# Turning x in 32 by 32 blocks on the vector engine instead of on TensorE, in a graph attention kernel

**Profiler page.** How to read it: one execution, slowest core, us unless ns; L and a number is a source line. 1 busy time by engine, 2 the same in 40 slices (tenths; PEclk the granted TensorE clock), 3 DMA queues, 4 the chain that set the end, 5 groups by cost and what they waited for, 6 DMA issues and landing times.

```text
span 1195.9 us, 20439 instructions
## 1 busy us (share of the span) xinstructions
PE 1178.8 (99%) x6329; PEld 1010.0 (84%) x6329; DVE 895.8 (75%) x1785; ACT 462.5 (39%) x770; POOL 483.3 (40%) x1016
## 2 busy tenths in 40 slices
PE   9999999999999999999999999999999999999995
PEld 8888888888888888888888888888888888888884
DVE  5567877777877777877777877777877777787777
ACT  4333334343334344334344234344334344334342
POOL 0134344444344444335444335434335434434432
PEclk9999999999999999999999999999999999999998
DMA  6111223221223221223231223221222231222111
GB/s 213 36 63 45 80 79 97 88 85 55 79 79 97 88 93 48 79 79 97 88 97 53 70 79 97 88 97 53 70 82 93 88 97 60 70 84 86 53 62 70
DMA packets 57326, 96.14 MB, mean 80 GB/s; under 512 B 14432, under 2 KB 14560, under 8 KB 57312
## 3 DMA queue, kind: packets, MB, share of 16 engines
q1 hardware_dynamic: 57312, 95.96, 24.8%
HBM read 62.19 MB, written 33.74 MB: 80 GB/s over the span
## 4 chain that ended last, share of the span: by engine, by line
PE 97%; DVE 2%; issue 1%; POOL 0%; ACT 0%; DVEq 0%; POOLq 0%
PE ring L294 44%; PE ring L320 10%; PE ring L322 10%; PE ring L321 9%; PE gram_ps L333 5%; PE gram_ps L334 5%; PE gram_ps L335 5%; PE xt_ps L301 5%; PE turn_ps L361 2%; PE ring L391 1%; PE gram_ps L294 0%; PE turn_ps L383 0%; DVE v_lo L645 0%; PE turn_ps L294 0%; DVE stats L842 0%
## 5 line engine op out<-in xcount | busy, mean ns | idle before, releaser
L645 DVE TENSOR_TENSOR t_lo<-ring,t_hi 128x512 fp32r<-128x512 f32 x256 | 173.3, 689 | 150.9 <-ACT t_hi L522 149.5
L294 PE MATMUL ring<-xt_hi,u_hi 128*128 128x512 f32 x640 | 249.4, 390 | 0.1
L294 PE MATMUL ring<-xt_hi,u_lo 128*128 128x512 f32 x640 | 249.1, 389 | 0.0
L294 PE MATMUL ring<-xt_lo,u_hi 128*128 128x512 f32 x640 | 249.0, 389 | 0.0
L522 ACT ACTIVATE t_hi<-ring 128x512 fp32r<-128x512 f32 x256 | 153.4, 599 | 183.5 <-PE ring L294 175.9
L320 PE MATMUL ring<-wvo_hi,xt_hi 128*128 128x512 f32 x512 | 211.5, 413 | 0.0
L522 ACT ACTIVATE v_hi<-ring 128x512 fp32r<-128x512 f32 x128 | 76.7, 599 | 326.2 <-PE ring L322 326.2
L322 PE MATMUL ring<-wvo_hi,xt_lo 128*128 128x512 f32 x512 | 200.6, 392 | 0.0
L321 PE MATMUL ring<-wvo_lo,xt_hi 128*128 128x512 f32 x512 | 199.4, 390 | 0.0
L333 PE MATMUL gram_ps<-t_hi,xt_hi 128*128 128x256 f32 x512 | 147.3, 288 | 0.1
L335 PE MATMUL gram_ps<-t_hi,xt_lo 128*128 128x256 f32 x512 | 144.7, 283 | 0.0
(11 more groups left out here) (142 smaller groups left out, 2076.2 us busy)
## 6 DMA issues: line engine op xcount, KB each, us to landing
x_nodes<-in_x SPq DMA_DIRECT2D x128, 256.0 KB, 2.8
out_y<-y_nodes SPq DMA_DIRECT2D x64, 256.0 KB, 2.0
out_y<-wo_raw SPq DMA_DIRECT2D x64, 256.0 KB, 2.0
wl_raw<-coef_dram SPq DMA_DIRECT2D x31, 512.0 KB, 3.5
wg_raw<-scale_dram SPq DMA_DIRECT2D x31, 256.0 KB, 3.7
wl_raw<-in_L_gnn_W_lang SPq DMA_DIRECT2D x4, 256.0 KB, 3.6
wg_raw<-in_L_gnn_W_grav SPq DMA_DIRECT2D x1, 1024.0 KB, 8.0
wo_raw<-in_L_gnn_W_O SPq DMA_DIRECT2D x1, 1024.0 KB, 10.1
```

The source lines that it names most:

```text
L294: last = nc.tensor.matmul(out, lhsT, rhs, start=(n == 0), stop=(n == len(pairs) - 1))
L645: return nc.vector.tensor_tensor(out, whole, hi.bitcast(F32), ALU.subtract)
```

**Starting point.**

| | before |
|---|---|
| time, median of 3 | 1197.85 us |
| profiled execution, its own time | 1198.31 us |
| span of the profile | 1195.9 us |
| busy share PE, DVE, ACT, POOL | 99%, 75%, 39%, 40% |
| granted TensorE clock | 0.996 of full |
| DMA | 96.14 MB, 57326 packets, 24.8% of 16 engines' span |
| PE transposes of x (L301) | x512, on the chain of waits 5% of the span |
| DVE low halves of x (L645, xt_lo) | x128, 87.6 us, mean 685 ns |
| DVE BATCH_NORM_STATS2 (L842) | x128, 82.0 us, mean 680 ns |
| ACT high halves of x (L522, xt_hi) | x128, 76.0 us, mean 594 ns |
| POOL copies of x (L1007) | x128, 135.5 us, mean about 1061 ns |
| POOL edges<-m_l,wg_raw, two full inputs (L1025) | x31, 48.2 us, mean 1554 ns |

**Computes.**

```python
z_l, z_g, v = h @ W_lang.T, h @ W_grav.T, h @ W_V.T
zn  = z_l / max(norm(z_l), EPS)
A_l = max(zn @ zn.T, 0) * not_eye
d2  = max(sq + sq.T - 2 * z_g @ z_g.T, 0)          # sq = row sums of z_g * z_g
A_g = exp(-d2 / (2 * sigma * sigma)) * not_eye
K_l, K_g = (A * adj / max((A * adj).sum(-1), EPS) for A in (A_l, A_g))
K   = w_l * K_l + (1 - w_l) * K_g                  # w_l = sigmoid(gate_logit)
out = (K @ v) @ W_O.T
y   = layernorm(x + out)                           # mean and variance over 512 features
```

**Modification.** x is loaded twice. First into `x_blocks`, 32 partitions at a time and in runs of 128 floats (512 bytes), in such an order that 32 by 32 block transposes on DVE give the turned x, with the features of a chunk in another order (the folded weights take the same order when they are split, so that setup alone changes there). Then into the output tile itself, in place of GpSimd's copy. The turned x lies in SBUF (`xt_whole`); ACT makes the high halves of all four graphs at the head of the round, GpSimd the low halves. The variance of the layernorm comes from sums of squares on ACT, the mean from a sum that goes with the residual; the last two rounds keep the batch-norm instruction in part. PE no longer turns x; its Grams begin with the two chunks that are ready first. Core of the diff:

```diff
 # SyncE
+            def load_blocks(rows):
+                for q in range(J):
+                    sp.dma_start(x_blocks[q * Q:(q + 1) * Q].rearrange("p b j c i -> p (b j) (c i)"),
+                                 rows[:, :, q * P:(q + 1) * P]).then_inc(blocks_loaded, 16)
...
                 if x_after is not None:
+                    sp.wait_ge(x_turned, GB * (g + 2))
+                    load_blocks(x_after)
+                if x_again is not None:
                     for b in range(GB):
-                        sp.wait_ge(x_copied, GB * g + b + 1)
-                        sp.dma_start(x_nodes[parity][:, b], x_after[b]).then_inc(x_loaded[parity][b], 16)
+                        sp.wait_ge(y_stored[b], 16 * (g - 1))
+                    sp.dma_start(y_nodes[parity], x_again).then_inc(y_loaded[parity], 16)
                 if g is not LAST:
                     scale_to_rows(g)
                     coef_to_rows(g)
 # TensorE
-            def turn_x(g, parity, b):
-                pe.wait_ge(x_loaded[parity][b], x_loads(g, parity))
-                for c in range(C):
-                    last = nc.tensor.transpose(xt_ps[:, c], x_nodes[parity][:, b, c * P:(c + 1) * P], ident[:])
-                last.then_inc(xt_made, 1)
...
-                early, late = GRAM_ORDER[:-1], GRAM_ORDER[-1:]
+                early, middle, late = GRAM_ORDER[:-2], GRAM_ORDER[-2:-1], GRAM_ORDER[-1:]
+                pe.wait_ge(t_hi_made, NT * (g + 1) - 2)
+                pe.wait_ge(t_lo_made, NT * (g + 1) - 2)
+                gram(g, parity, 0, early)
+                gram(g, parity, 2, early)
                 pe.wait_ge(t_hi_made, NT * (g + 1) - 1)
                 pe.wait_ge(t_lo_made, NT * (g + 1) - 1)
-                gram(g, parity, 0, early)
-                gram(g, parity, 2, early)
+                gram(g, parity, 0, middle)
+                gram(g, parity, 2, middle)
 # ScalarE
+            def sum_squares(g, parity, b):
+                act.wait_ge(mean_made, g + 1)
+                if b == 0 and g is not FIRST:
+                    act.wait_ge(var_made, g)
+                nc.scalar.activation(deviation[:, b], y_nodes[parity][:, b], ACT.Square, bias=ln_mean[:, b:b + 1],
+                                     accum_out=ln_square[:, b:b + 1]).then_inc(squares_made, 1)
 # VectorE
-            def split_x(g, parity, b):
-                dve.wait_ge(xt_hi_made, GB * g + b + 1)
-                lo_of(xt_lo[parity][:, :, b], xt_ps[:], xt_hi[parity][:, :, b]).then_inc(xt_lo_made, 1)
+            def turn_x(g, b, first=False):
+                dve.wait_ge(blocks_loaded, 16 * J * (g + 1))
+                if not first:
+                    dve.wait_ge(xt_hi_made, GB * (g - 1) + b + 1)
+                    dve.wait_ge(xt_lo_made, GB * (g - 1) + b + 1)
+                nc.vector.transpose(xt_whole[:, :, b].rearrange("p c (j k) -> p j c k", k=Q), x_blocks[:, b])\
+                    .then_inc(x_turned, 1)
...
-                nc.vector.tensor_tensor(y_nodes[parity][:, b], ring[b][:], y_nodes[parity][:, b], ALU.add)\
-                    .then_inc(resid_made, 1)
+                nc.vector.scalar_tensor_tensor(out=y_nodes[parity][:, b], in0=ring[b][:], scalar=1.0,
+                                               in1=y_nodes[parity][:, b], op0=ALU.mult, op1=ALU.add,
+                                               accum_out=ln_sum[:, b:b + 1]).then_inc(resid_made, 1)
...
             def iteration(g, parity, first=False):
-                split_x(g + 1, 1 - parity, 0)
+                turn_x(g + 1, 0)
+                turn_x(g + 1, 1)
                 if before:
                     split_k(g - 1)
+                turn_x(g + 1, 2)
+                turn_x(g + 1, 3)
                 mask_diagonal(g, 0)
                 mask_diagonal(g, 1)
...
-                if before:
-                    bn(*before, 2)
-                    bn(*before, 3)
-                    layernorm_start(*before[:1])
+                edges_gt(g)
                 for t in range(NT):
+                    if t == 0 and before:
+                        layernorm_start(g - 1)
                     split_t(g + 1, t)
-                    if t == 1:
-                        edges_gt(g)
                 sum_k(g)
 # GpSimd
-            def copy_x(g, parity, to_stored=True):
+            def split_x(g, parity):
                 for b in range(GB):
-                    pool.wait_ge(xt_made, GB * g + b + 1)
-                    if to_stored:
-                        pool.wait_ge(y_stored[b], 16 * (g - 1))
-                    nc.gpsimd.tensor_tensor(y_nodes[parity][:, b], x_nodes[parity][:, b],
-                                            row_scale[:, 1, 0:1].broadcast_to([P, D]), ALU.mult).then_inc(x_copied, 1)
+                    pool.wait_ge(xt_hi_made, GB * g + b + 1)
+                    nc.gpsimd.tensor_tensor(xt_lo[parity][:, :, b], xt_whole[:, :, b], xt_hi[parity][:, :, b].bitcast(F32),
+                                            ALU.subtract).then_inc(xt_lo_made, 1)
...
             def iteration(g, parity, before=2, last=False):
-                copy_x(g, parity, to_stored=before == 2)
+                if not last:
+                    split_x(g + 1, 1 - parity)
                 node_scale(g)
```

More of the change, by code:

```diff
@@ L42 @@
 NG = B // GB
-LAST = NG - 1
+FIRST, LAST = 0, NG - 1
 A = 2
@@ L49 @@
 NEWTON = 3
+Q = 32
+J = N // Q
 WARM_UP = 16
@@ L62 @@
 NORMALISE_AFTER = {3: (0,), 5: (1,), 6: (2,), 7: (3,)}
+SQUARES_AFTER = ((), (0,), (1, 2), (3,))
 GRAM_ORDER = [e for e, a in PROJECT_ORDER[:C]]
@@ L83, in attention_layernorm @@
         wvo_lo = sb("wvo_lo", [P, C, D], F32R)
-        x_nodes = [sb(f"x_nodes{i}", [P, GB, D]) for i in range(2)]
+        x_blocks = sb("x_blocks", [P, GB, J, C, Q])
+        xt_whole = sb("xt_whole", [P, C, GB, N])
         xt_hi = [sb(f"xt_hi{i}", [P, C, GB, N], F32R) for i in range(2)]
@@ L93, in attention_layernorm @@
         v_lo = sb("v_lo", [P, GB, D], F32R)
-        p_diag = sb("p_diag", [P, GB, A, N])
         p_l = sb("p_l", [P, GB, N])
         q_g = sb("q_g", [P, GB, N])
-        s_l = sb("s_l", [P, GB, N])
-        m_l = sb("m_l", [P, GB, N])
         d_g = sb("d_g", [P, GB, N])
@@ L115, in attention_layernorm @@
         ln_part = sb("ln_part", [P, 5, GB])
+        ln_sum = sb("ln_sum", [P, GB])
+        ln_square = sb("ln_square", [P, GB])
         ln_mean = sb("ln_mean", [P, GB])
+        deviation = sb("deviation", [P, GB, D])
         ln_var = sb("ln_var", [P, GB])
@@ L133, in attention_layernorm @@
         y_nodes = [sb("y_nodes", [P, GB, D])[:], wo_raw[:]]
+        in_wv = wv_raw[:].rearrange("p c d -> p (c d)")
+        p_diag = in_wv[:, :A * GB * N].rearrange("p (b a n) -> p b a n", a=A, b=GB)
+        s_l, m_l = (in_wv[:, (A + i) * GB * N:(A + i + 1) * GB * N].rearrange("p (b n) -> p b n", b=GB) for i in range(2))
         in_wl = wl_raw[:].rearrange("p c d -> p (c d)")
@@ L158, in attention_layernorm @@
         ring = [psum(f"ring{i}", [P, D]) for i in range(RING)]
-        xt_ps = psum("xt_ps", [P, C, N])
+        turn_s_ps = psum("turn_s_ps", [P, GB, N])
         gram_ps = psum("gram_ps", [P, GB, A, N])
@@ L181, in attention_layernorm @@
         wvo_made, wvo_hi_made, wvo_lo_made = sem("wvo_made"), sem("wvo_hi_made"), sem("wvo_lo_made")
-        x_loaded = [[sem(f"x_loaded{i}_{b}") for b in range(GB)] for i in range(2)]
+        blocks_loaded = sem("blocks_loaded")
+        y_loaded = [sem(f"y_loaded{i}") for i in range(2)]
         y_stored = [sem(f"y_stored{b}") for b in range(GB)]
-        xt_made, t_made, v_made, o_made = sem("xt_made"), sem("t_made"), sem("v_made"), sem("o_made")
+        x_turned, t_made, v_made, o_made = sem("x_turned"), sem("t_made"), sem("v_made"), sem("o_made")
         gram_made, turned = sem("gram_made"), sem("turned")
@@ L191, in attention_layernorm @@
         v_hi_made, v_lo_made = sem("v_hi_made"), sem("v_lo_made")
-        x_copied, resid_made = sem("x_copied"), sem("resid_made")
+        resid_made = sem("resid_made")
         pl_copied, diag_masked, diag_made, q_made = sem("pl_copied"), sem("diag_masked"), sem("diag_made"), sem("q_made")
@@ L203, in attention_layernorm @@
         scaled_made, kt_made, kt_hi_made, kt_lo_made = sem("scaled_made"), sem("kt_made"), sem("kt_hi_made"), sem("kt_lo_made")
+        mean_made, squares_made = sem("mean_made"), sem("squares_made")
         stats_made, ln_part_made, var_made = sem("stats_made"), sem("ln_part_made"), sem("var_made")
@@ L210, in by_rows, with by_feature, by_chunk, y_loads @@
             return w.rearrange("(c p) d -> p c d", p=P)
-        def x_loads(g, parity):
+        def by_feature(w):
+            return w.rearrange("p (q c i) -> p c q i", c=C, i=Q)
+        def by_chunk(w):
+            return w.rearrange("p (c q i) -> p c q i", c=C, i=Q)
+        def y_loads(g, parity):
             return 16 + (g - parity) * 8
@@ L225, in _ @@
             sp.dma_start(wg_raw[:], by_rows(w_grav)).then_inc(wg_loaded, 16)
-            for b in range(GB):
```

(150 more changed lines are left out.)

**Forecast.** PE, busy for 99% of the span, was taken to bound the kernel: 1197.85 less 56 us of transposes gave 1142 us. With a small new wait the likeliest time was 1148 us, range 1138 to 1190.

**Outcome.** Change in run time: -4.9%.

The kernel after took 1138.80 us (median of 4 runs, 1138.45 to 1141.29) beside 1198.03 us for the kernel before on the same chip (median of 4, 1197.45 to 1199.04). The ratio is 0.9509, 95% interval 0.9493 to 0.9526: 59 us faster. The forecast was 1148 us, range 1138 to 1190.

The account below looks back on a forecast made before the run.

Parts of the forecast that it names:

- The term for the transposes: On PE: four transposes a graph, 0.44 us on the chain, sixteen a round, 1.75 us; 56 us over 32 rounds.
- the sum: Whole kernel: 1197.85 us less 56 us for the transposes removed from PE, giving 1142 us.
- The price of a turn on DVE: Four block transposes a round on DVE: 2.4 us at another 128x512 instruction's price, 4.8 at double.
- The room at the head of the round: DVE, ahead of the diagonal: about 2 us idle; doubled turns would delay the first Gram turn over 1 us a round.
- The way of the scale through DRAM: Small write behind x's loads: scale 2 to 4 us late, 2.8 us slack, costing PE nothing to 1.2 us a round.
- the likeliest case: Whole kernel: nearly the whole gain with a small new wait, 1148 us; faster given 0.78.
- Its way to a slower kernel: 512-byte loads at half rate, scale over 5 us late, PE waits over 2 us a round: about 1215 us; slower 0.18.
- DVE's relief: DVE loses low halves of x, batch-norm and half the small layernorm steps, some 5.5 us a round; gains four block transposes.

**Why the prediction was right.**

**The main cause.** The change takes sixteen transposes a round out of TensorE's stream, and that stream alone sets the length of a round. From the first to the last sum of K the kernel took 1091.3 us before and 1036.6 after, and PE was busy for all of it in both. With sixteen transposes of the identity put back in the kernel after, waiting for nobody and read by nobody, the same stretch took 1091.4 us and the kernel 1195.99 us. So the kernel was only 0.17% (0.06 to 0.28%) faster than before, which keeps some 2 us of the 59 that had been gained, with the new loads, the turns on DVE, the squares on ACT and the low halves on GpSimd all still in place.

**The term for the transposes** was 1.75 us a round and 56 us in all, from the 0.44 us that four of them take on the chain. Measured: rounds of 35.72 us before (a few up to 0.36 us longer) and 33.95 after. 1.77 us a round is the term; the few longer rounds, which the kernel after does not show, add about 1 us, and shorter setup another 2 to 4 us (1.8 in the profile, the rest an estimate). Here the sum was 3 us short of the measured 59. The range reached only 4 us below that sum (1142 to 1138), so the measured 1138.8 us lie at its very edge: that the number fell inside was partly luck, while the mechanism is shown.

**The price of a turn on DVE** was left open between 0.6 and 1.2 us, as no row had one. A block transpose of 128x512 took 0.67 us, 0.60 in a packed stream: the cheap end. The Trainium skill, "VectorE: DVE Perf Modes", section "The three transpose paths", warns that DVE turns only 32x32 blocks and can't turn a 128x128 tile in one go. That agrees with this kernel, in which the loads place the blocks: in runs of 512 bytes, 256 KB land after 4.5 us, against 2.8 us in whole rows before.

**The room at the head of the round** was read rightly. The forecast saw some 2 us of idle DVE time there (1.7 us in the timeline) and said that turns at double the price would hold the first Gram turn up by over 1 us a round. With every turn done twice PE waited 1.1 us for it and turned it 1.67 us later in the round; the next turn waited as well, a round grew by 1.98 us, and the kernel took 1200.22 us: no gain left at all. But not all of that is the 2.4 us of turns that were added. K's low half, in the same stretch, took 1.48 us for 0.65, so DVE had 2.84 us more to do before the Gram could be turned, and about 1.2 us of it cost nothing. DVE is busy for 69% of the span and still has those 1.2 us to give at that place.

**The way of the scale through DRAM** was the doubtful path, said to come 2 to 4 us late against 2.8 us of slack, at a cost of nothing to 1.2 us a round. It came 1.3 us late in the round shown (write to POOL's start 6.7 us for 5.3), 0.9 us on average, and cost PE nothing. This step makes 6 of the 9 us by which the forecast was too high (1148 - 1142): the likeliest case had a small new wait in every round, and there was none. The other 3 us are those of the sum above. The path itself is real: with 1.25 MB more loaded ahead of the write the scale came another 3.4 us late, PE waited for the last value's low half, a round grew by 1.3 us and the kernel took 1175.5 us, so about 2.1 us of slack are left. Lateness of 0.9 + 3.4 = 4.3 us had cost 1.3 us, which puts the whole slack at 3.0 us, near the 2.8 of the forecast. Its way to a slower kernel, over 5 us late for 1215 us, was thus the right mechanism with the right slack; what it had too dear was the queue.

**DVE's relief** was counted as worth nothing while PE is full, and that held: the kernel before, with its batch-norms cut to 32 of 512 features, had 32 us less of DVE work in the rounds and was 1.1 us shorter there, with the usual round at 35.72 us as before. It took 1195.0 us in all, 0.3% less; 1.4 us of that came at the end of the kernel, where DVE is on the chain.

**What to carry to other kernels.**

Where one engine's stream has no gaps, price a change by the instructions it takes out of that stream, each at its spacing on the chain and not at its listed duration (0.11 us against 0.27 us for a transpose here), and give other engines' savings the value zero. Then look for slack place by place: an engine at 69% had 1.2 us to give at the head of the round, and moving work to it succeeded because the price of the moved instruction was the low one. When work is added to such a place, look also at how the instructions already there change: one of them went from 0.65 to 1.48 us. New bulk loads should be followed to the next small transfer behind them on their queue, since that one may be on the way of a result.

**What the runs showed of the hardware.**

The same DVE subtraction of 128x512, both inputs in SBUF (K's low half), took 0.65 us in the kernel after, 1.21 us before and 1.48 us with the turns doubled. In the two slow cases GpSimd was already in the middle of an instruction that reads SBUF. The kernel before, on DVE and on POOL:

```profile
337.18 1.21 DVE L645 TENSOR_TENSOR kt_lo<-kt_whole,kt_hi 128x512 fp32r<-128x512 f32 x1
...
336.79 1.04 POOL L1007 TENSOR_TENSOR y_nodes<-x_nodes,row_scale 128x512 f32<-128x512 f32 x1 [0.98 <-DMA out_y<-y_nodes]
```

GpSimd ended at 337.83, and 0.56 us later DVE did. In the kernel after the subtraction starts at 356.98, before GpSimd's first low half at 357.21, and is fast. In the first round of the kernel before GpSimd had nothing to do and it took 0.69 us. With the turns doubled GpSimd's low halves start at 375.02, before the subtraction at 375.39. The Trainium skill, "SBUF — State Buffer", section "Who interferes with whom", says that a DVE instruction with two SBUF inputs contends with a GpSimd instruction that reads SBUF, and that the order of issue decides which of two contenders is blocked; the traces agree with it (1.21 and 1.48 us where GpSimd was first, 0.65 us where it was not). No run isolated it. DVE instructions with one input in PSUM ran at 0.65 to 0.69 us beside GpSimd's low halves.

Sums that go with another instruction add a read of the accumulator: 0.08 us on DVE behind each residual, 0.19 us on ACT behind each square. In the timelines of the kernel after the next DVE instruction starts together with the read, 0.61 us after the residual's start, as without one; on ACT it starts 0.09 to 0.10 us behind the read's start. Both stand off the chain here.
